# Second layer's router spread over the attention units, one quad per eight units, its scatters released one at a time

**Profiler page.** One profiled execution on the slowest core, in us unless ns is written; L12 is line 12 of the kernel. 1 busy time (PEld: TensorE's weight loads), 2 busy tenths in 40 slices (PEclk: granted clock), 3 DMA queues, 4 the chain that ended last, 5 costly groups with the idle time before them and its releaser, 6 DMA issues.

```text
span 646.2 us, 18743 instructions
## 1 busy us (share of the span) xinstructions
PE 476.0 (74%) x6235; PEld 329.4 (51%) x6235; DVE 513.3 (79%) x2557; ACT 314.0 (49%) x602; POOL 340.4 (53%) x341
## 2 busy tenths in 40 slices
PE   2334399997828989898989879788678789995000
PEld 1223278886614545554545545455446668884000
DVE  6758878888868989898889898898957898888412
ACT  1000278887605555555555554335246578884000
POOL 3587778047357364636363512166772620377773
PEclk9999999999958999999999998899997899998555
DMA  9951256566664535453535340711121445674422
GB/s 269 359 168 45 79 159 188 145 169 155 190 191 140 164 132 164 135 162 135 162 131 165 125 144 19 237 49 44 54 80 58 135 137 145 163 197 131 129 70 64
DMA packets 107378, 90.26 MB, mean 140 GB/s; under 512 B 11041, under 2 KB 99618, under 8 KB 106914
## 3 DMA queue, kind: packets, MB, share of 16 engines
q1 hardware_dynamic: 72706, 59.84, 29.9%
q0 software_dynamic: 8192, 16.79, 9.1%
q10 hardware_dynamic: 26400, 12.61, 6.8%
HBM read 47.25 MB, written 41.94 MB: 138 GB/s over the span
## 4 chain that ended last, share of the span: by engine, by line
PE 41%; DVE 32%; POOL 9%; issue 8%; DMA 5%; ACT 3%; SPq 0%; DVEq 0%; POOLq 0%; ACTq 0%
PE banks L1637 13%; DVE by_token L850 9%; POOL by_token L511 5%; PE banks L1648 5%; PE banks L1625 5%; PE banks L1543 3%; DMA k_stack<-k_by_part 3%; POOL rows_by_expert L567 2%; PE banks L1401 2%; PE banks L1377 2%; DVE by_token L966 2%; PE banks L1351 2%; DVE mparts L855 1%; DVE st L951 1%; PE banks L1326 1%
## 5 line engine op out<-in xcount | busy, mean ns | idle before, releaser
L567 POOL DMA_INDIRECT rows_by_expert<-by_token,posi x120 | 120.5, 1004 | 66.9 <-issue 33.0
L850 DVE CUSTOM_DVE_ANT_0 by_token<-banks,konst_sb 128x128 f32<-128x128 f32 (+1 forms) x512 | 146.9, 351 | 9.2 <-PE banks L1301 8.5
L669 ACT ACTIVATE pT<-banks 128x1536 f32<-128x1536 f32 x64 | 92.8, 1450 | 48.3 <-PE banks L1379 48.3
L1637 PE MATMUL banks<-xT,pT 128*64 128x128 f32 x1536 | 108.8, 285 | 4.2 <-DVE gT L1198 3.9
L511 POOL DMA_INDIRECT yg<-results_by_tile,tilepos x64 | 61.9, 968 | 80.4 <-PE banks L1379 33.1
L782 ACT ACTIVATE pT<-w_experts 128x384 f32 x192 | 89.9, 515 | 15.7 <-PE banks L1648 7.0
L1637 PEld LDWEIGHTS banks<-xT,pT 128*64 128x64 f32 x1536 | 85.3, 140 | 21.3 <-issue 18.0
L511 POOL DMA_INDIRECT by_token<-results_by_tile,tilepos x64 | 61.1, 954 | 54.3 <-DMA results_by_tile<-ysb 35.1
L663 ACT ACTIVATE mT<-banks 128x256 bf16<-128x256 f32 x64 | 24.6, 384 | 77.1 <-PE banks L1326 77.1
L1648 PE MATMUL banks<-pT,gT 128*64 128x128 f32 x768 | 59.5, 276 | 3.0 <-DVE ysb L1212 3.0
L1212 DVE TENSOR_TENSOR ysb<-banks,w_experts 128x128 f32<-128x128 f32 x192 | 46.5, 283 | 13.1 <-issue 9.8
(11 more groups left out here) (160 smaller groups left out, 1017.1 us busy)
## 6 DMA issues: line engine op xcount, KB each, us to landing
xt<-rows_by_expert SPq DMA_DIRECT2D x192, 64.0 KB
results_by_tile<-ysb ACTq DMA_DIRECT2D x96, 128.0 KB
q_stack<-q_by_part SPq DMA_DIRECT2D x8, 1024.0 KB, 7.3
k_stack<-k_by_part SPq DMA_DIRECT2D x8, 1024.0 KB, 7.5
q_by_part<-q_parts SPq DMA_DIRECT2D x16, 384.0 KB, 3.3
k_by_part<-k_parts SPq DMA_DIRECT2D x16, 384.0 KB
x_resident<-in_x SPq DMA_DIRECT2D x8, 256.0 KB, 6.0
w_experts<-in_w_gu SPq DMA_DIRECT2D x1, 2048.0 KB, 10.8
```

Of the source, the lines that this page charges most:

```text
L567: pool.indirect_dma_start(out=rows_dram, out_offset=bass.IndirectOffsetOnAxis(ap=posi[:, c:c + 1], axis=0), in_=rows_of(f, q)[:, j // TOPK ...
L669: nc.scalar.activation(pT[:, s % 2, :], banks[:, 3:6, :].rearrange("p a q -> p (a q)"), ACT.Exp, scale=SCALE).then_inc(a_exp, 1)
L850: last = nc.vector.tensor_tensor_reduce(masked[:, (3 * g + qt) * P:(3 * g + 2 * qt + 1) * P], of, lag, 1.0, NEG * NEG_BELOW, ALU.add, ALU. ...
L1637: last = nc.tensor.matmul(bank[2 + k % 2][h * HALF:(h + 1) * HALF, at:at + P], w_tile[:, 2 * k + i, which * F + h * HALF:which * F + (h + ...
```

**Starting point.**

| | before |
|---|---|
| median of 3 runs | 651.52 us |
| the profiled execution's own time | 648.84 us |
| its span | 646.2 us |
| TensorE busy | 476.0 us, 74% |
| VectorE busy | 513.3 us, 79% |
| ScalarE busy | 314.0 us, 49% |
| GpSimd busy | 340.4 us, 53% |
| scatters (L567), both layers | 120 in the trace, 1004 ns each |
| mean granted TensorE clock | 0.928 |

**Task.**

```python
x = x + 0.5 * moe(layernorm(x))          # x: 16 x 256 x 128, f32: 4096 tokens
x = x + attention(layernorm(x))          # 16 heads of 8, causal
x = x + 0.5 * moe(layernorm(x))
# moe: logits = xt @ Wg.T + bg; top 2 of 16 experts, softmax weights
#      gate, up = xt @ Wgu[e] + bgu; glu = min(gate, 7) * sigmoid(1.702 * gate)
#      out = ((clip(up) + 1) * glu) @ Wd[e] + bd[e], weighted sum over the two
```

**Change tried.** The router of the second layer starts a quad every eight units, at unit 12 + 8q, and its steps stand at fixed units after that. `top2` is cut into `top` and `picks`, one unit apart; logits and ranks are read by VectorE at the start of the unit after the one in which TensorE makes them. GpSimd's root of a quad is taken inside the loop over pairs. The scatters of quads 0 to 3 stand between the gathers of that loop, each released by the scores' semaphore of its unit; quad 4's are released by the transposed scores of the last eight units; quads 5 to 7 (24 scatters, before 16 of quads 6 and 7) are issued in the first expert pass of the second layer, released by its pairs.

```diff
-GROUPS_2 = ((0, 2), (2, 4), (4, 5), (5, 6), (6, 7), (7, 8))
-ROUTED_FROM = TURNS_A * UNITS - 20
+ROUTER_UNIT = {"stats": 12, "normalise": 13, "turn": 14, "logits": 18, "read_logits": 19, "top": 19, "picks": 20, "ranks": 21, "read_ranks": 22, "positions": 22}
+COUNTS_UNIT, SUMS_UNIT = 47, 49
...
-        def router_step(n, first):
-
-            q, odd = divmod(n - ROUTED_FROM - first, 2)
-            return q if not odd and 0 <= q < MERGED else None
+        def router_at(n, step):
+
+            q, later = divmod(n - ROUTER_UNIT[step], 2 * GRP)
+            return q if later == 0 and 0 <= q < MERGED else None
...
-                        if latest:
-                            gather_pair(x + 2, every[0:2], of_units)
+                        n = 2 * GRP * (x - 1)
+                        scored = [(a_s, min(n + u + 3, B * GRP)) for u in range(1, 9)]
+
+                        def scatter_one(i):
+                            if x >= 4:
+                                scatter(1, range((x - 4) * QUAD * TOPK + i, (x - 4) * QUAD * TOPK + i + 1), scored[i:i + 1])
+
+                        def gather_one(j):
+                            if latest:
+                                gather_pair(x + 2, every[j:j + 1], of_units)
+
+                        scatter_one(0)
+                        gather_one(0)
+                        scatter_one(1)
+                        gather_one(1)
                         if later:
                             root_of_pair(x + 1)
-                        if latest:
-                            gather_pair(x + 2, every[2:8], of_units)
-                        if x == 6:
-                            root(1, 0, *GROUPS_2[0])
-                            root(1, 1, *GROUPS_2[1])
...
+                        scatter_one(2)
+                        gather_one(2)
+                        if x >= 2:
+                            root(1, x - 2, x - 2, x - 1)
+                        scatter_one(3)
+                        gather_one(3)
...
-                    root(1, 2, *GROUPS_2[2])
-                    scatter(1, of_quads(0, 2), by_step[0:16])
-                    root(1, 3, *GROUPS_2[3])
-                    scatter(1, of_quads(2, 5), by_step[16:40])
-                    root(1, 4, *GROUPS_2[4])
-                    scatter(1, of_quads(5, 6), by_step[40:48])
+                    scatter(1, of_quads(4, 5), [(a_st, B * GRP - 8 + u) for u in range(1, 9)])
+                    root(1, MERGED, MERGED, MERGED + 1)
                 else:
-                    root(1, 5, *GROUPS_2[5])
-                    scatter(1, of_quads(6, 8))
+                    root(1, MERGED + 1, MERGED + 1, NQ)
+                    by_pairs = [pace for k in range(1, PAIRS - 3) for pace in [(s_xTp, 2 * PAIRS + k)] + [(s_y, 2 * PAIRS + k - 3)] * (k in (11, 14, 17, 20))]
+                    scatter(1, of_quads(5, NQ), by_pairs)
...
+                    steps = (("read_logits", read_logits), ("read_ranks", read_ranks), ("stats", spread)) if before else \
+                        (("normalise", normalise), ("top", top), ("picks", picks), ("positions", positions))
+                    for step, do in steps:
+                        if router_at(n, step) is not None:
+                            do(router_at(n, step))
```

More of the change, by code:

```diff
@@ L276, in cum_bank @@
             return bank[7][:, 0:2 * E] if p < SIDES else counts_bank(p)[:, P + E:P + 3 * E]
-        def router_step(n, first):
-            q, odd = divmod(n - ROUTED_FROM - first, 2)
-            return q if not odd and 0 <= q < MERGED else None
-        def first_table(n, step):
-            return n == ROUTED_FROM + (13, 15)[step]
+        def router_at(n, step):
+            q, later = divmod(n - ROUTER_UNIT[step], 2 * GRP)
+            return q if later == 0 and 0 <= q < MERGED else None
         def reads_until(n):
-            return sum(ROUTED_FROM + 2 * q + first <= n for q in range(MERGED) for first in (3, 5)) + \
-                2 * (n >= ROUTED_FROM + 13) + (n >= ROUTED_FROM + 15)
+            return sum(2 * GRP * q + ROUTER_UNIT[step] <= n for q in range(MERGED) for step in ("logits", "ranks")) + \
+                2 * (n >= COUNTS_UNIT) + (n >= SUMS_UNIT)
         last_results = by_token.rearrange("p (n c) -> p n c", c=C)
@@ L620, in _ @@
-                        if x == 6:
-                            root(1, 0, *GROUPS_2[0])
-                            root(1, 1, *GROUPS_2[1])
-                    every_unit = B * GRP
-                    by_step = [pace for u in range(every_unit - 13, every_unit - 1)
-                               for pace in ((a_s, min(u + 3, every_unit)), (a_mTp, min(u + 2, every_unit)), (a_st, u + 1), (a_pv, u))]
-                    root(1, 2, *GROUPS_2[2])
-                    scatter(1, of_quads(0, 2), by_step[0:16])
@@ new lines, in _ @@
+                        scatter_one(3)
+                        gather_one(3)
+                        scatter_one(4)
+                        gather_one(4)
+                        gather_one(5)
+                        scatter_one(5)
+                        gather_one(6)
+                        scatter_one(6)
+                        gather_one(7)
+                        scatter_one(7)
+                    scatter(1, of_quads(4, 5), [(a_st, B * GRP - 8 + u) for u in range(1, 9)])
+                    root(1, MERGED, MERGED, MERGED + 1)
+                else:
+                    root(1, MERGED + 1, MERGED + 1, NQ)
+                    by_pairs = [pace for k in range(1, PAIRS - 3) for pace in [(s_xTp, 2 * PAIRS + k)] + [(s_y, 2 * PAIRS + k - 3)] * (k in (11, 14, 17, 20))]
+                    scatter(1, of_quads(5, NQ), by_pairs)
@@ L740, in router @@
             def router(t, s):
-                q = router_step(t * UNITS + s, 2)
+                q = router_at(t * UNITS + s, "turn")
                 if q is not None:
@@ L963, in normalise @@
                         nc.vector.memset(last_row[:, :, LAST:C], 1.0)
-                    dve.wait_ge(s_rstd, len(GROUPS) + group_of(q) + 1 if f == 1 else root_of(q) + 1)
+                    dve.wait_ge(s_rstd, len(GROUPS) + q + 1 if f == 1 else root_of(q) + 1)
                     for t in range(QUAD * q, QUAD * q + QUAD):
@@ L988, in read_logits, with top @@
                     read(q, "logits", nc.vector.tensor_copy(lg[:, q, :, :], logits_bank(f, q).rearrange("p (n e) -> p n e", n=QUAD)))
-                def top2(q):
+                def top(q):
                     ts = slice(QUAD * q, QUAD * q + QUAD)
@@ L998, in top2, with picks @@
                     ch.mark(nc.vector.tensor_tensor(gap[:, ts], mx[:, ts, 0], mx[:, ts, 1], ALU.subtract))
+                def picks(q):
+                    ts = slice(QUAD * q, QUAD * q + QUAD)
                     ch.wait()
@@ L1011, in top2 @@
                     nc.vector.tensor_tensor(macc[:, before(q) + 1, :], macc[:, before(q), :], msum[:, q, :], ALU.add).then_inc(s_mask, 1)
+                def top2(q):
+                    top(q)
+                    picks(q)
                 def read_ranks(q):
@@ L1040, in split_biases, with spread @@
                     nc.vector.tensor_copy(bias_lo[:, :], bias_in[:, :]).then_inc(s_setup, 1)
+                def spread(q):
+                    stats(q)
+                    variances(q, q + 1)
                 def router(t, s, before):
                     n = t * UNITS + s
-                    even = n if s % GRP == 0 else n - 1 if s % GRP == 3 else -1
-                    if before:
[L1047 to L1056, removed]
+                    steps = (("read_logits", read_logits), ("read_ranks", read_ranks), ("stats", spread)) if before else \
[3 more added lines that the diff above has]
+                            do(router_at(n, step))
+                    if before:
+                        if n == B * GRP - 4:
+                            spread(MERGED)
+                        if n == B * GRP - 2:
                             normalise(MERGED)
                         return
[L1059 to L1068, removed]
+                    if n == COUNTS_UNIT:
                         table_counts(2)
-                    if first_table(n, 1):
+                    if n == SUMS_UNIT:
                         table_rest(2)
@@ L1461, in bank7_free @@
                 n = t * UNITS + s
-                if router_step(n, 2) is not None:
-                    pe.wait_ge(s_xnT, NQ + router_step(n, 2) + 1)
-                elif router_step(n, 3) is not None or router_step(n, 5) is not None:
+                if router_at(n, "turn") is not None:
+                    pe.wait_ge(s_xnT, NQ + router_at(n, "turn") + 1)
+                elif router_at(n, "logits") is not None or router_at(n, "ranks") is not None or n in (COUNTS_UNIT, SUMS_UNIT):
                     pe.wait_ge(s_read, reads_until(n))
@@ L1503, in unit @@
                     project_out(steps.project)
-                if any(router_step(n, first) is not None for first in (2, 3, 5)):
```

(11 more changed lines are left out.)

**After the run.** New time over old: 1.0345, so slower.

The change made the kernel slower: 674.07 us (672.36 to 678.51, 10 runs) against 652.2 us (648.34 to 656.05, 10 runs), a ratio of 1.0345, 95% interval 1.0312 to 1.0378. The profiled execution took 677.29 us.

The account below looks back on a forecast made before the run. The prediction took VectorE to set the pace in attention, with TensorE close behind. Waits removed, TensorE getting ahead and work taken back gave 6 + 5 - 3 = 8 us gained, so 643.5 us, range 634 to 651.

Parts of the forecast that it names:

- VectorE sets the pace, and moving its work changes little: Attention units: VectorE busy 35.63 us of 40, TensorE 37.42; the moved work, about 6 us per quad, mostly only changes places.
- 6 us of waits go, as a unit now lies between maker and reader: Late block of attention: of 7.7 us VectorE waits for ranks, root and logits, 6 us go with a unit between steps.
- The root's wait: Late block: VectorE's 2.1 us wait for the root from GpSimd, counted in the 7.7 us of waits that could go.
- 5 us more, as TensorE gets ahead: Plain units: VectorE waits 4.6 us per 32 units for scores; TensorE getting ahead gains about 5 us over some 48 units.
- 3 us back for TensorE's work in full units: Router work on nearly full TensorE, plus transfers and GpSimd work meeting the next pair's parts, takes back 3 us.
- The scatters in the expert pass cost nothing much: Expert pass: 24 scatters at 1.26 us, 30 us in a pass of over 44 us, should cost nothing much.
- The rival for a slower kernel: Extra transfer behind each gather makes stacks late; six boundaries lose 2 us each, about 655 us; chance of slower 0.10.

**Why the prediction was wrong.**

The forecast was 643.5 us, faster, with a range of 634 to 651; the kernel took 674.07 us, against 652.2 before.

**The main cause.** Spread over all units, the router's steps on TensorE (transposes, logits, ranks, each through bank 7, which the attention's own small products use in every unit) cost 26.8 us of the time from the first to the last exponential; packed into the last 20 units they cost 5.2 us. The difference, 21.6 us, matches the 21.8 us by which attention grew. It was measured by leaving these steps out of both kernels, with ScalarE's copy and VectorE's two reads that go with them: then attention takes 278.2 us with the router packed and 278.4 us spread. The whole program falls from 674.07 to 646.96 us (one run) without them; the kernel before falls by 7.6 us, to 643.19. That the match is so close is in part luck. Without these steps the other losses and gains of spreading cancelled: 11.5 us were lost up to the 44th of the 64 units and 11.3 us gained after it, and a late root on GpSimd, worth 5.6 us of attention in the changed kernel, stood among the losses.

**"VectorE sets the pace, and moving its work changes little": right about the work, wrong about what bounds.** VectorE's busy time stayed (513.3 and 515.1 us). The work moved was put at about 6 us per quad; leaving it out took away 26.5 us for six quads, 4.4 each. The trace before had TensorE busier (37.42 of 40 us) than the VectorE that was said to set the pace (35.63). After the change engines that wait for each other in turn set the pace: with VectorE's router work left out and TensorE's kept, eight units still took 37.4 us, against 32.2 in most of attention before. Leaving out the 26.5 us of VectorE's work in the kernel before won only 10.1 us of attention.

**"6 us of waits go, as a unit now lies between maker and reader": failed.** The wait for ranks did go (4.4 to 0.4 us). The wait for logits rose from 1.2 to 6.9 us, because a unit between the steps in the program is none in time: TensorE could make the logits only when VectorE had read the attention's product out of the same bank, at the end of its unit (1.27 us idle), and VectorE's next instruction was the read of these logits (1.16 us idle). I had looked at the distance of the router's steps from each other and not at who held the bank.

**The root's wait** was counted among those that go, and rose from 2.1 to 7.1 us. The change puts it behind eight scatters that are released by the last units. With the root taken three scatters earlier the kernel took 666.09 us, 8.0 us less.

**"5 us more, as TensorE gets ahead": failed.** VectorE's waits for the scores rose from 5.7 to 8.3 us over attention. They fell to 1.4 us when TensorE's router steps were left out of the changed kernel: TensorE would have got ahead, had it not been given these steps.

**"3 us back for TensorE's work in full units": the right mechanism, mis-sized by far, and the step that turned the forecast round.** Where 3 us were put, moving these steps cost 21.6 us of attention. The matmuls are about 2.0 us per quad (1.06 logits, 0.60 transposes, 0.31 ranks), and the price per eight units was 5.5 us (41.0 to 35.5 with the steps left out). Part of the rest is the clock: in 332.36 to 336.36 us TensorE was busy 1.68 us of 4, and in the next 3 us it was busy throughout at a granted clock of 0.50, that is 1.2 GHz in place of 2.4. With zeros multiplied in the waits the clock stayed at 1.00, eight units took 39.0 us, and the kernel 667.55 us. The Trainium skill, "TensorE: Matmul & The Clock Gate", section "HAM oscillation — how this bites in real kernels", describes a matmul loop in which waits for DMA throttle TensorE, so that each next burst starts cold. The trace agrees in that the burst behind the waits ran at 0.50, here with waits of 0.4 to 1.1 us for VectorE and ScalarE; but 2.0 us of the 5.5 are all that the zeros, which cost TensorE time themselves, won back here.

**"The scatters in the expert pass cost nothing much": right.** From the first pair of that pass to the first of the last gathers it was 66.8 us before and 67.9 us after.

**The rival for a slower kernel** (one more transfer behind each gather makes the stacks late, 655 us) had the right sign by the wrong mechanism. Units 16 to 23, which have no scatter yet, took 40.55 us, and units 24 to 31, with eight, 41.01.

What stays open: how the 5.5 us per group divide exactly among own matmuls, handovers and clock (no run changed the handovers alone, and none gave the router a bank of its own, so that the shared bank is the cause is read from the waits and not shown by a run), and how much of the cheapness of the last 20 units comes from the attention's lighter work there and how much from several steps sharing one wait.

**What to carry to other kernels.**

Before a step is spread over a loop, ask what it shares with the loop: a step of 1 us on a bank that another engine must first read cost two waits here, one on either side, each time it stood in a full unit, and less than its own length where the engine waited anyway. A busy share near 90% on two engines that wait for each other left no room here. To find out, leave one engine's half of the work out of both placements, and compare its price in the two. Work released by the last step of a loop goes behind whatever somebody else needs from the same queue: eight scatters ahead of one root cost 8.0 us.

**What the runs showed of the hardware that was not expected.**

Matmuls of zeros added into a bank that was accumulating anyway made a slower kernel faster: 674.07 to 667.55 us, with the mean granted clock from 0.92 to 1.00 in a group of eight units (314.83 to 355.85 us, against 313.42 to 352.41 us). Short waits were followed by half clock: TensorE was busy 2.73 us of the 4 from 315.1 to 319.1 us, with one wait of 1.27 us in them, and in the next 3.1 us the granted clock was 0.51; the stretch from maxima to exponential took 3.01 us in place of 1.82. The length of a single wait doesn't tell: with TensorE's router steps left out it waited up to 1.5 us at a time in the same eight units, and the clock stayed at 1.00.
